# Layer 1's diffusion update: features scaled ahead of the stencil, and the neighbours along the sequence added by TensorE

### What is the reference?

```python
def _L1_cond_ref(y, zX, zY, zR, dx, dy):          # dx = dy = 1
    yp_x = jnp.pad(y, ((0, 0), (0, 0), (1, 1)), mode='reflect')
    lap_x = (yp_x[:, :, :-2] - 2.0 * y + yp_x[:, :, 2:]) / (dx * dx)     # along the 256 features
    yp_y = jnp.pad(y, ((0, 0), (1, 1), (0, 0)), mode='reflect')
    lap_y = (yp_y[:, :-2, :] - 2.0 * y + yp_y[:, 2:, :]) / (dy * dy)     # along the 64 places of a sequence
    return zX[:, :, None] * lap_x + zY[:, :, None] * lap_y + zR[:, :, None] * y * (1.0 - y)

def _L1_ffn_ref(x, W_in, b_in, W_out, b_out):     # x is du_dt
    ...
    x_sim = quantize_a16(x)                       # amax = max |x| over all of x
    hidden = gelu(x_sim @ W_in_sim + b_in)
    ...
```

### What does the change do?

`X` is multiplied by zX (VectorE, `xx`) and by zY (GpSimd, `xy`) one chunk ahead. TensorE multiplies `xx` by `lap` and adds, into the same PSUM bank, four products of the identity with `xy`: over columns 0 to 62 of each sequence into 1 to 63, over 1 to 63 into 0 to 62, and two over the single edge columns. VectorE adds `db` to this sum straight from PSUM and takes the maximum. `us`, `ub`, `ab` and their operations go. ScalarE now makes all of `cb` (8 batches of the second half where it made 4). PSUM holds two chunks of sums instead of one. TensorE's and VectorE's loops over chunks 3 to 7 are unrolled. (The lists of semaphore names change with it and are left out.)

```diff
--- before.py
+++ after.py
@@ -589,8 +589,11 @@
     place(nc, m, "st", [P, KF1, D], F32, W + 34 * KB)
     place(nc, m, "st2", [P, KF1, D], F32, W + 42 * KB)
     place(nc, m, "stq", [P, KF1, D], BF16, W + 50 * KB)
-    for i, name in enumerate(("ub", "cb", "db", "ab", "us")):
-        place(nc, m, name, [P, 2, CH], F32, W + (54 + 4 * i) * KB)
+
+    place(nc, m, "xx", [P, 2, KD, CH], F32, W + 54 * KB)
+    place(nc, m, "xy", [P, 2, KD, CH], F32, W + 62 * KB)
+    place(nc, m, "cb", [P, KD, CH], F32, W + 78 * KB)
+    place(nc, m, "db", [P, KD, CH], F32, W + 82 * KB)
     place(nc, m, "identb", [P, P], BF16, W + 74 * KB)
     place(nc, m, "mx1", [P, 2 * NC], F32, W + 75 * KB)
     place(nc, m, "nzR", [P, BATCH], F32, W + 76 * KB)
@@ -675,18 +678,24 @@
     zX, zY, zR = (m.zxyz[:, ts(i, BATCH)] for i in range(3))
 
 
-    with nc.psum_tensor("l1_lap", [P, 2, CH], F32) as ps_lap, \
+    with nc.psum_tensor("l1_lap", [P, 2, KD, CH], F32) as ps_lap, \
             nc.psum_tensor("l1_wt", [P, 2, 1024], BF16) as ps_w, nc.Block() as block:
 
         @block.tensor
         def _(pe):
             def body(c, rep):
-                for h in range(KD):
-                    if rep >= 1:
-                        pe.wait_ge(sem.du_a, 2 * c - 1 + h)
+
+                pe.wait_ge(sem.xx_done, 2 * c + 2)
+                for h in range(KD):
+                    if rep >= 2:
+                        pe.wait_ge(sem.du_done, 2 * c - 3 + h)
                     for k in range(KD):
-                        last = nc.tensor.matmul(ps_lap[:, h], m.lap[:, k, ts(h, P)], m.X[:, k, ds(c * CH, CH)],
-                                                start=k == 0, stop=k == KD - 1)
+                        nc.tensor.matmul(ps_lap[:, rep % 2, h], m.lap[:, k, ts(h, P)], m.xx[:, rep % 2, k], start=k == 0, stop=False)
+                    pe.wait_ge(sem.xy_done, 2 * c + h + 1)
+                    sums, x = by_batch(ps_lap[:, rep % 2, h]), by_batch(m.xy[:, rep % 2, h])
+                    for to, at in ((slice(0, 63), slice(1, 64)), (slice(1, 64), slice(0, 63)), (slice(0, 1), slice(1, 2)),
+                                   (slice(63, 64), slice(62, 63))):
+                        last = nc.tensor.matmul(sums[:, :, to], m.ident[:], x[:, :, at], start=False, stop=to.start == 63)
                     last.then_inc(sem.lap_mm, 1)
             body(0, 0)
             body(1, 1)
@@ -700,9 +709,8 @@
                     j, k = (4 * g + i) // KD, (4 * g + i) % KD
                     last = nc.tensor.transpose(ps_w[:, g % 2, ts(i, P)], m.stq[:, j, ts(k, P)], m.identb[:])
                 last.then_inc(sem.win_mm, 1)
-            segments(pe, [3, NC], body)
-
-        ACT_BATCHES = (BPC, BPC // 2)
+            for c in range(3, NC):
+                body(c, c)
 
         @block.scalar
         def _(act):
@@ -711,15 +719,9 @@
                     i = 2 * c + h
 
                     if rep >= 1:
-                        act.wait_ge(sem.du_u, i - 1)
-                    at = apart(act, c * CH)
-                    nc.scalar.activation(by_batch(m.us[:, h])[:, :, 0:64:63], by_batch(m.X[:, h, ds(at, CH)])[:, :, 1:63:61],
-                                         ACT.Identity, scale=2.0).then_inc(sem.us_edge, 1)
-
-                    if rep >= 1:
                         act.wait_ge(sem.du_d, i - 1)
                     at = apart(act, c * BPC)
-                    for b in range(ACT_BATCHES[h]):
+                    for b in range(BPC):
                         last = nc.scalar.activation(m.cb[:, h, ts(b, SEQ)], m.X[:, h, ds((at + b) * SEQ, SEQ)], ACT.Identity,
                                                     bias=m.zk[:, ds(at + b, 1)], scale=m.nzR[:, ds(at + b, 1)])
                     last.then_inc(sem.du_c, 1)
@@ -764,71 +766,57 @@
                 dve.wait_ge(sem.w1_scale, n + 1)
                 nc.vector.reciprocal(s1[:, a], s1[:, s]).then_inc(sem.w1_dve, 1)
 
+            def scaled_x(c):
+                for h in range(KD):
+                    if c >= 2:
+                        dve.wait_ge(sem.lap_mm, 2 * (c - 1))
+                    nc.vector.tensor_tensor(by_batch(m.xx[:, c % 2, h]), by_batch(m.X[:, h, ts(c, CH)]),
+                                            per_batch(zX[:, ts(c, BPC)]), ALU.mult).then_inc(sem.xx_done, 1)
+
             def body(c, rep):
+                if c + 1 < NC:
+                    scaled_x(c + 1)
                 for h in range(KD):
                     i = 2 * c + h
-                    dve.wait_ge(sem.us_mid, i + 1)
-                    dve.wait_ge(sem.us_edge, i + 1)
-                    nc.vector.tensor_tensor(by_batch(m.ub[:, h]), by_batch(m.us[:, h]), per_batch(zY[:, ds(c * BPC, BPC)]), ALU.mult)\
-                      .then_inc(sem.du_u, 1)
                     dve.wait_ge(sem.lap_mm, i + 1)
-                    nc.vector.tensor_tensor(by_batch(m.ab[:, h]), by_batch(ps_lap[:, h]), per_batch(zX[:, ds(c * BPC, BPC)]), ALU.mult)\
-                      .then_inc(sem.du_a, 1)
-                for h in range(KD):
-                    i = 2 * c + h
-                    dve.wait_ge(sem.du_u, i + 1)
-                    dve.wait_ge(sem.du_a, i + 1)
-                    nc.vector.tensor_tensor(m.ab[:, h], m.ab[:, h], m.ub[:, h], ALU.add).then_inc(sem.du_b, 1)
-                for h in range(KD):
-                    i = 2 * c + h
                     dve.wait_ge(sem.du_d, i + 1)
-                    dve.wait_ge(sem.du_b, i + 1)
-                    nc.vector.tensor_tensor(m.du[:, c, h], m.ab[:, h], m.db[:, h], ALU.add).then_inc(sem.du_done, 1)
+                    nc.vector.tensor_tensor(m.du[:, c, h], ps_lap[:, c % 2, h], m.db[:, h], ALU.add).then_inc(sem.du_done, 1)
                 for h in range(KD):
                     i = 2 * c + h
                     dve.wait_ge(sem.du_done, i + 1)
                     i2 = apart(dve, i)
                     nc.vector.tensor_reduce(m.mx1[:, ds(i2, 1)], m.du[:, c, h], AX.X, ALU.max, apply_absolute_value=True)\
                       .then_inc(sem.du_max, 1)
+            scaled_x(0)
             weights_scale(0, m.st, WIN_A, WIN_S)
             body(0, 0)
             weights_scale(1, m.st2, WOUT_A, WOUT_S)
             body(1, 1)
             body(2, 2)
-            segments(dve, [3, NC], body)
+            for c in range(3, NC):
+                body(c, c)
             dve.wait_ge(sem.w1_dve, 6)
 
         @block.gpsimd
         def _(pool):
             def body(c, rep):
 
-                for h in range(KD):
-                    i = 2 * c + h
-                    if rep >= 1:
-                        pool.wait_ge(sem.du_u, i - 1)
-                    at = apart(pool, c * CH)
-                    x = by_batch(m.X[:, h, ds(at, CH)])
-                    pool.tensor_tensor(by_batch(m.us[:, h])[:, :, 1:63], x[:, :, 0:62], x[:, :, 2:64], ALU.add).then_inc(sem.us_mid, 1)
-
-                b0 = ACT_BATCHES[1]
-                own = slice(b0 * SEQ, CH)
-                batches = ds(c * BPC + b0, BPC - b0)
-                if rep >= 1:
-                    pool.wait_ge(sem.du_d, 2 * c)
-                pool.tensor_tensor(by_batch(m.cb[:, 1, own]), by_batch(m.X[:, 1, ds(c * CH + b0 * SEQ, CH - b0 * SEQ)]),
-                                   per_batch(m.nzR[:, batches], BPC - b0), ALU.mult).then_inc(sem.du_c_pool, 1)
-                pool.wait_ge(sem.du_c_pool, 2 * c + 1)
-                pool.tensor_tensor(by_batch(m.cb[:, 1, own]), by_batch(m.cb[:, 1, own]), per_batch(m.zk[:, batches], BPC - b0),
-                                   ALU.add).then_inc(sem.du_c_pool, 1)
+                if c + 1 < NC:
+                    scaled_x(c + 1)
                 for h in range(KD):
                     i = 2 * c + h
                     if rep >= 1:
                         pool.wait_ge(sem.du_done, i - 1)
                     pool.wait_ge(sem.du_c, i + 1)
-                    if h == 1:
-                        pool.wait_ge(sem.du_c_pool, 2 * c + 2)
                     pool.tensor_tensor(m.db[:, h], m.cb[:, h], m.X[:, h, ds(c * CH, CH)], ALU.mult).then_inc(sem.du_d, 1)
 
+            def scaled_x(c):
+                for h in range(KD):
+                    if c >= 2:
+                        pool.wait_ge(sem.lap_mm, 2 * (c - 1))
+                    pool.tensor_tensor(by_batch(m.xy[:, c % 2, h]), by_batch(m.X[:, h, ts(c, CH)]),
+                                       per_batch(zY[:, ts(c, BPC)]), ALU.mult).then_inc(sem.xy_done, 1)
+            scaled_x(0)
             segments(pool, range(NC + 1), body)
 
     with nc.psum_tensor("l1_red", [P, CH], F32) as ps, nc.Block() as block:
@@ -2103,8 +2091,8 @@
 
 L0_SEMS = """prepared ids_loaded cw_loaded cn_loaded cwr_pool cwr_dve cwr_act prep_pool prep_load prep_pe prep_hot prep_dve tok_mm tok_act y_added turn_mm
 h1_act h1_mm g_act sums g_mm h2_act h2_mm h3_act h3_mm th_act th_mm coupl_b cs_done t_done y_upd x1_part x1_sum""".split()
...
```

(4 more changed lines are left out.)

### What did one profiled run look like?

One profiled execution on the slowest core, in us unless ns is written; L12 is line 12 of the kernel. 1 busy time (PEld: TensorE's weight loads), 2 busy tenths in 40 slices (PEclk: granted clock), 3 DMA queues, 4 the chain that ended last, 5 costly groups with the idle time before them and its releaser, 6 DMA issues. The chain is left out here.

```text
span 1351.9 us, 22457 instructions
## 1 busy us (share of the span) xinstructions
PE 1176.7 (87%) x6584; PEld 858.2 (63%) x6585; DVE 768.8 (57%) x1490; ACT 706.3 (52%) x1385; POOL 472.5 (35%) x515
## 2 busy tenths in 40 slices
PE   4999995464977679999998999999999579999995
PEld 3533331121444447877886777777777479999995
DVE  3715457786988986434332234343342679777773
ACT  2444443763976654543353434455344378777763
POOL 2200000783337666000001133222343247766764
PEclk9999998777988889999998999999999889999998
DMA  6000000100001223223204001101133984555543
GB/s 211 1 0 0 0 0 1 62 0 0 0 4 59 63 62 125 63 70 102 76 0 86 1 33 48 37 13 45 47 104 109 270 282 80 88 92 83 89 68 40
DMA packets 79345, 85.07 MB, mean 63 GB/s; under 512 B 15404, under 2 KB 72228, under 8 KB 79140
## 3 DMA queue, kind: packets, MB, share of 16 engines
q1 hardware_dynamic: 56610, 52.08, 14.0%
q0 software_dynamic: 16608, 27.08, 9.8%
q10 hardware_dynamic: 6050, 4.99, 1.2%
HBM read 52.79 MB, written 31.33 MB: 62 GB/s over the span
## 5 line engine op out<-in xcount | busy, mean ns | idle before, releaser
L1933 POOL DMA_INDIRECT out<-eo,zw x78 | 137.6, 1764 | 51.9 <-DVE eo L2083 39.2
L74 PE MATMUL ex_h<-zxH,w1c 128*128 128x256 f32 x624 | 122.8, 290 | 3.4 <-DVE w1c L2051 1.9
L1511 PE MATMUL l_e<-w2F,h3a 128*64 128x256 f32 x1024 | 115.8, 381 | 0.5 <-issue 0.5
L74 PE MATMUL ex_o<-ewHL,exH 128*128 x624 | 114.0, 283 | 0.0
L74 PEld LDWEIGHTS ex_h<-zxH,w1c 128*128 128x128 f32 x624 | 100.7, 193 | 5.2 <-DVE w1c L2051 3.3
L1834 POOL COPY w2F<-we 128x512 f32 x64 | 38.4, 616 | 179.5 <-PE l_e L1511 167.5
L74 PEld LDWEIGHTS ex_o<-ewHL,exH 128*128 128x128 f32 x624 | 97.3, 192 | 0.0
L1115 ACT ACTIVATE h2H__4216<-l_h,biases 128x512 fp32r<-128x512 f32 x64 | 44.2, 690 | 100.2 <-PE l_h L74 95.2
L1005 PE MATMUL l_h<-gH,w_out 128*128 128x512 f32 x128 | 62.1, 485 | 39.0 <-POOL gL L967 34.2
L1511 PEld LDWEIGHTS l_e<-w2F,h3a 128*64 128x64 f32 x1024 | 71.8, 137 | 37.8 <-issue 2.4
L422 PE MATMUL l_h<-Y,cnw 128*128 128x512 f32 x192 | 89.4, 609 | 2.6 <-PEq L196 2.6
(11 more groups left out here) (324 smaller groups left out, 3230.9 us busy)
## 6 DMA issues: line engine op xcount, KB each, us to landing
cw<-in_c_w SPq DMA_DIRECT2D x64, 256.0 KB, 3.0
zr<-z_rows SPq DMA_DIRECT2D x78, 129.0 KB, 2.7
z_rows<-pad SPq DMA_DIRECT2D x32, 258.0 KB, 5.9
ew<-in_ew POOLq DMA_DIRECT2D x12, 512.0 KB, 10.5
X<-in_xT SPq DMA_DIRECT2D x8, 512.0 KB, 9.1
out<-xt ACTq DMA_DIRECT2D x8, 512.0 KB
cw<-in_c_wT SPq DMA_DIRECT2D x8, 256.0 KB, 7.1
raw_w<-in_f_w SPq DMA_DIRECT2D x2, 1024.0 KB, 6.9
```

The source lines that it names most:

```text
L74: last = nc.tensor.matmul(out, weights[a], data[b], start=start and n == 0, stop=stop and n == len(PARTS) - 1)
L1511: last = nc.tensor.matmul(ps_e[ts(b % 2, SEQ), q % 2, 0:D], m.h3a[:, k, ts(b, SEQ)], w2[q % 2][:, k, columns(b)], start=k == 0, stop=k == ...
L1933: pool.indirect_dma_start(out, bass.IndirectOffsetOnAxis(ap=m.zw[:, p % KEPT, half, 1:2].bitcast(I32), axis=0), m.eo[:, t % RING], None, c ...
```

### What were the times without the change?

| what | value |
|---|---|
| median of 3 runs | 1359.88 us |
| the profiled execution | 1353.7 us, its span 1351.9 us |
| TensorE / VectorE / ScalarE / GpSimd busy, whole span | 1176.7 / 768.8 / 706.3 / 472.5 us |
| update stage, first product to last maximum | 240.4 to 316.6 us |
| L688 products with `lap`, 64 passes over 512 columns | 41.0 us busy |
| TensorE's granted clock, 250:260, 260:270, 270:280, 280:290, 290:300 us | 0.75, 0.67, 0.56, 0.78, 0.88 |

### What happened to the run time?

Change in run time: +0.39%.

| | us |
|---|---|
| before, median of 9 runs | 1359.95 (1358.04 to 1361.96) |
| after, median of 9 runs | 1365.04 (1363.00 to 1369.39) |
| ratio, 95% interval | 1.0039, 1.0027 to 1.0050 |
| spans of the profiled executions | 1351.9 before, 1363.2 after |

A forecast was written before the change was run, and what follows sets the result against it. TensorE was taken to bound the update stage: from near 278 us, five chunks of 8.0 us plus 3 us for the lower clock and 2 us for the last add and maximum, 6 us lost, giving 1366 us, range 1357 to 1375.

The forecast's parts named there:

- VectorE set the pace and no longer will: Layer 1 update stage: VectorE, busy 10.00 of 10.00 us, loses about 4.0 of its 8.4 us a chunk and stops setting the pace.
- TensorE will need 8.0 us a chunk: Update stage: doubled columns take TensorE 7.3 us a chunk; with the narrow products 8.0, making it the limit.
- bound of 1.5 us: TensorE's products over 8 columns: unhidden weight loads cost up to 8 x 0.19 = 1.5 us a chunk, less what is overlapped.
- ScalarE's copies of the weights will come 3 us later: At the weight transposes: ScalarE, making 16 batches a chunk instead of 12, starts its copies near 278 instead of 271.89 us.
- TensorE has five chunks left then: After the copies of the transposed weights: TensorE still has five whole chunks to do, 5 x 8.0 = 40 us.
- The lower clock behind the hole will cost 3 us: After TensorE's idle time at the transposes: first passes run at the lower clock level, adding 3 us.
- The stages behind are untouched: After the update stage: no change in time; only the 6 us lost in the update stage count.
- The sum: Update stage from near 278 us: 40 + 3 + 2 us, ending at 323 instead of 316.6, so 6 us lost.
- The other side: Update stage: nearly free small products, early transposes and full clock end it at 313.5, about 1356.5 us; chance of faster 0.13.

### Why was the prediction right: the exchange of limits held, and the errors of the sum partly cancelled?

The main cause first. The change frees VectorE and loads TensorE with the same sum. A chunk was paced by VectorE at 8.3 us (its maxima in the kernel before start at 300.51 and 308.85 us); now it is paced by TensorE at 7.71 us, since the identity products double its columns (four times 0.42 us for each half) and add narrow products on top. With the wide identity products left out, the update stage took 64.8 us instead of 78.95 and the kernel 1348.67 us beside 1358.83 for the kernel before. What the exchange still gives, 1.1 us over the last five chunks, is more than eaten by their later start: TensorE's five last chunks begin only after the weight transposes, which wait for ScalarE, 37.2 us into the stage instead of 33.3. With TensorE's fourth chunk put ahead of the transposes, and nothing else changed, the kernel took 1354.72 us, faster than before (0.9966, 0.9954 to 0.9979).

Point by point:

- *VectorE set the pace and no longer will.* Held. It is busy for 5.50 of 10.00 us in the steady part, and its add waited 31.3 us in all for TensorE. The change was to take 4.0 of VectorE's 8.4 us a chunk away; its operations in a steady chunk of the changed kernel still add up to 5.15 us (2.51 for the two scalings, 1.37 for the adds, 1.27 for the maxima). The forecast hadn't counted that the scaling that stays now takes 2.51 us a pair from SBUF beside GpSimd, where it took 0.68 us each from PSUM. This changed nothing, as TensorE is slower still.
- *TensorE will need 8.0 us a chunk.* It needs 7.71. This is 7.3 for the passes over 504 and 512 columns and 0.7 for the narrow ones in the forecast, and 6.82 and 0.89 in the runs (6.82 us a chunk with the narrow products left out). The 7.3 doubled a row of 3.70 us for eight passes, which holds a wait and the tail of its last pass; without a gap the passes follow each other every 0.42 to 0.43 us. The narrow ones stay below their bound of 1.5 us, and three of their weight loads took 0.41 us together, where one alone takes 0.19. By the Trainium skill, FP8 and Floating Point Precision, section TensorE Precision Notes, true float32 goes through the array in four passes. At one column a cycle, as this trace has it for bfloat16 (at full clock, from 336 us on, products over 512 columns follow each other every 0.22 us), that makes an estimate of 4 x 512 / 2.4 GHz = 0.853 us for a product of 512 columns. The trace agrees: two recorded passes of 0.427 us.
- *ScalarE's copies of the weights will come 3 us later, to near 278 us, and TensorE has five chunks left then.* The copies came 3.9 us later into the stage (35.4 instead of 31.5). The direction and the reason were right but incomplete. Giving half of the second half back to GpSimd brought 2.4 us, so that much is ScalarE's extra work, and only that of the chunks after its second set of weights counts. The other part was not in the sum: ScalarE starts that second set 1.7 us later (18.9 us into the stage instead of 17.2). In the trace VectorE's weight scale, which releases it, stands behind the new scaling of X and behind an add that waits for TensorE's first chunk; no run isolated this. The forecast also let TensorE begin at the end of the copies, where it began 1.1 us before it. The two errors nearly cancelled; TensorE began at 278.92 us, in a stage that itself started 1.3 us later.
- *The lower clock behind the hole will cost 3 us.* It cost 1.2. From 278.92 to 283.95 the first half of the fourth chunk took 5.03 us where later halves take 3.86, and the granted clock, 0.50 between 278 and 281, was 0.94 between 281 and 284. The term was taken from a row of eight passes that ran at the lower level as a whole; here the clock rose sooner. Why it did is open: in the kernel before, at the same place, it was still 0.53 between 276 and 279, over 2 us behind the start of the fourth chunk at 273.70.
- *The stages behind are untouched.* Not quite. From the last maximum to the next block it took 73.3 us instead of 72.25. The granted clock between 330 and 340 us was 0.70 after the change, and 1.00 before it, where the feed-forward part had begun 4 us earlier. In the four experiments this stretch is 72.8 to 73.6 us. Whether it belongs to the change or to where the clock happened to rise was not isolated.
- *The sum.* From TensorE's fourth chunk to the last maximum the forecast had 5 x 8.0 + 3 + 2 = 45 us; it took 41.8: 5 x 7.71, 1.2 and 2.0. So the stage, which was to lose 6 us, lost 2.8: 3.9 by the later start, less 1.1 in the five chunks, which took 42.9 us before. The gain there is small because the kernel before was quick at its very end. Its last chunk took only 6.5 us: GpSimd had stopped, and VectorE's two pairs of adds took 1.28 us each, where they took 2.31 and 2.12 us in the chunk ahead. The time itself came out at 1365.04 us for 1366 predicted, as 1.0 us behind the stage and 1.3 us ahead of it, where the code is the same, were added to the 2.8. So the direction and the mechanism are shown; that the number hit within 1 us is partly luck.
- *The other side: faster if the narrow products cost nothing and the transposes come through early.* Neither condition was met, but they were the right places to look. Without the narrow products the kernel is level with the one before (1.0002, 0.9989 to 1.0015); with TensorE's standstill filled it is faster (0.9966).

### What carries over to other kernels?

Moving adds to TensorE as products with the identity is not free because the array has idle time: in float32 a 512-column product cost 0.85 us here, more than VectorE's 0.69 us for adding 512 columns from PSUM, and each edge product over 8 columns cost two passes of 0.11 us. Before such a move, set the new pace of the loaded engine against the old pace of the freed one, chunk by chunk; here that was 7.71 against 8.3. Ask too what the old pace is made of: some 1.9 us of the 8.3 (an estimate: 2.31 + 2.12 less 2 x 1.28) went to adds that VectorE made slowly beside GpSimd, and a kernel that only kept these apart wasn't tried. Then look for the places where the newly limiting engine stands in order behind work of another engine (here weight transposes behind ScalarE's copies), and give it a chunk to do first: that one line shortened the stage by 7.6 us, more than the change had lost.

### What did the runs show of the hardware beyond that?

Some operations of VectorE and GpSimd hold each other up when both read SBUF. These are rows of the changed kernel's timeline:

```profile
248.21 0.95 DVE L765 TENSOR_SCALAR s<-s 128x8 f32<-128x8 f32 x1
...
257.65 2.50 POOL L811 TENSOR_TENSOR db<-cb,X 128x512 f32<-128x512 f32 x2
...
260.45 0.17 DVE L765 TENSOR_SCALAR s<-s 128x8 f32<-128x8 f32 x1
...
273.30 1.28 DVE L773 TENSOR_TENSOR xx<-X,zxyz 128x512 f32<-128x512 f32 x2
...
289.78 2.51 DVE L773 TENSOR_TENSOR xx<-X,zxyz 128x512 f32<-128x512 f32 x2
290.03 3.39 POOL L811 TENSOR_TENSOR db<-cb,X 128x512 f32<-128x512 f32 x2
```

Two of VectorE's scalings take 1.28 us when GpSimd starts nothing beside them and 2.51 us when GpSimd's `db` runs. The two `db` take 3.39 us then, where they take 2.50 at 257.65, beside VectorE's maximum of the weights. All four take 3.64 us together (289.78 to 293.42), about as long as one after another (1.28 + 2.50). VectorE's small weight-scale operation (128 x 8) took 0.95 us beside GpSimd's `db` at 248.21, and 0.17 us at 260.45 with GpSimd idle. The Trainium skill, SBUF — State Buffer, section Who interferes with whom, says that a VectorE instruction with two SBUF inputs contends with a GpSimd instruction that reads SBUF, and that one with at most one, outside the 2-port modes, does not. The trace agrees for the two-input scaling, and for VectorE's add `du`, which takes one of its inputs from PSUM and keeps its 0.69 us beside GpSimd everywhere. The small operation has one SBUF input and was held up all the same; in which mode it ran, no row shows.
